# Loading an FFN's 16-bit weights with casting DMAs in place of casts on two engines

## The edit

Eight DMAs on GpSimd's queue read each fp32 weight tile and write it to SBUF as fp16. They are issued after `x_root(3)`, where the first three casts stood. The casts on GpSimd and ScalarE are gone. SyncE's queue loads the fp32 copy after everything else, on one semaphore; VectorE waits for it ahead of the loop that has the checks.

```diff
@@ SyncE
-            for k in range(KT):
-                if k == KT - 2:
-                    sp.dma_start(bias_g[:, :], bias.partition_broadcast(P)).then_inc(bias_in, 16)
-                sp.dma_start(w_raw[:, k, :], w_rows[k]).then_inc(w_in[k], 16)
+            sp.dma_start(bias_g[:, :], bias.partition_broadcast(P)).then_inc(bias_in, 16)
             for k in range(KH):
                 load_ctx(1, k)
...
             for t in range(TPB + 1, NT):
                 load_x(t)
+            for k in range(KT):
+                sp.dma_start(w_raw[:, k, :], w_rows[k]).then_inc(w_raw_in, 16)
@@ GpSimd
             x_root(3)
-            for k in range(3):
-                cast_w(k)
+            for k in range(KT):
+                pool.dma_start(w16[:, k, :], w_rows[k]).then_inc(w16_in[k], 16)
             y_root(0, 0)
-            cast_w(3)
-            cast_w(4)
-            cast_w(5)
@@ ScalarE
             keep_high(0)
-            cast_w(6)
-            cast_w(7)
             quantise_ctx(1, 0)
@@ VectorE
+            dve.wait_ge(w_raw_in, 16 * KT)
             with dve.Fori(LOOP.start + 2, LOOP.stop) as t:
@@ TensorE, first_ffn
-                    pe.wait_ge(w16_pool, k + 2)
+                    pe.wait_ge(w16_in[k], 16)
+                    pe.wait_ge(w16_in[k + 1], 16)
...
-                pe.wait_ge(w16_act, 2)
+                pe.wait_ge(w16_in[6], 16)
+                pe.wait_ge(w16_in[7], 16)
```

More of the change, by code:

```diff
@@ L119, in gated_quant_matmul_ffn_kernel @@
         ctx_in = [sem(f"ctx_in{i}") for i in range(KT)]
-        w_in = [sem(f"w_in{i}") for i in range(KT)]
+        w16_in = [sem(f"w16_in{i}") for i in range(KT)]
+        w_raw_in = sem("w_raw_in")
         out_written = sem("out_written")
@@ L132, in gated_quant_matmul_ffn_kernel @@
         ctx_u8_ready, ctx_q_pool, ctx_q_dve = sem("ctx_u8_ready"), sem("ctx_q_pool"), sem("ctx_q_dve")
-        w16_pool, w16_act = sem("w16_pool"), sem("w16_act")
         att_done, y_ready, y_stats_ready, y_mv_ready = sem("att_done"), sem("y_ready"), sem("y_stats_ready"), sem("y_mv_ready")
@@ L249, in centre_ctx @@
                                         ALU.mult).then_inc(ctx_q_pool, 1)
[L251 to L254, removed]
             def add_bias(t):
@@ L328, in quantise_ctx @@
                                      scale=inv2[:, :]).then_inc(ctx_u8_ready, 1)
-            def cast_w(k):
-                act.wait_ge(w_in[k], 16)
-                nc.scalar.copy(w16[:, k, :], w_raw[:, k, :]).then_inc(w16_act, 1)
             def keep_xT(t, s):
```

## The computation

```python
def fake_quant(x, s, z):
    return (jnp.clip(jnp.round(x / s + z), 0, 255) - z) * s

x = x + jnp.tanh(g_xattn[0]) * jnp.matmul(fake_quant(layernorm(x), s1, z1), fake_quant(ctx, s2, z2))
w = weight * weight_scale
x = x + jnp.tanh(g_ffn[0]) * (jnp.einsum('bsi,oi->bso', layernorm(x), w) + bias)
```

## Baseline

| what | before |
|---|---|
| timed runs | 123.34, 124.98, 125.1 us; median 124.98 |
| span of the profiled execution | 122.3 us |
| TensorE / VectorE busy | 103.9 us (85%) / 103.1 us (84%) |
| GpSimd / ScalarE busy | 56.2 us (46%) / 37.0 us (30%) |
| chain that ended last | VectorE 43%, TensorE 37%, issue 10%, DMA 4% |
| bytes read / written in HBM | 17.31 MB / 4.19 MB |

### One profiled run, no edit

The page is one execution under the profiler, slowest core; times in us unless marked ns, Lnnn a source line. Parts: engine busy times, 40 slices in busy tenths (PEclk is TensorE's granted clock), DMA queues, the critical chain, the costliest instruction groups (busy, mean ns, idle before and its releaser), DMA issues.

```text
span 122.3 us, 1939 instructions
## 1 busy us (share of the span) xinstructions
PE 103.9 (85%) x602; PEld 54.9 (45%) x602; DVE 103.1 (84%) x175; ACT 37.0 (30%) x43; POOL 56.2 (46%) x52
## 2 busy tenths in 40 slices
PE   3962768958889969979599997999999999999990
PEld 3951333413354434624164435444644464454570
DVE  0689979899999999999979979977976789979941
ACT  4035676703067089192060004100600060003000
POOL 3039063690593959989835024701910290057000
PEclk9999589999999999999999999999999999999999
DMA  3899999999999994022002200210040022002222
GB/s 127 241 416 420 411 410 410 410 409 413 407 405 410 407 362 184 0 86 91 0 0 86 86 0 0 101 70 0 15 152 5 0 80 95 0 0 86 90 108 67
DMA packets 7494, 21.58 MB, mean 176 GB/s; under 512 B 960, under 2 KB 1216, under 8 KB 7488
## 3 DMA queue, kind: packets, MB, share of 16 engines
q1 hardware_dynamic: 7488, 21.50, 45.2%
HBM read 17.31 MB, written 4.19 MB: 176 GB/s over the span
## 4 chain that ended last, share of the span: by engine, by line
DVE 43%; PE 37%; issue 10%; DMA 4%; POOL 2%; SPq 1%; DVEq 0%
PE ffn_bank L673 18%; PE att_bank L653 9%; DVE norm L452 7%; DVE x_stats L388 6%; DVE x_u L406 6%; DVE y_stats L441 4%; PE ffn_bank L689 4%; DVE y L431 4%; DMA y<-x 4%; DVE y L464 4%; PE yT_bank L648 3%; DVE x_q L412 3%; DVE n_lo L458 2%; DVE ctx_q L425 2%; POOL x_alpha L237 2%
## 5 line engine op out<-in xcount | busy, mean ns | idle before, releaser
L673 PE MATMUL ffn_bank<-w,n_hi 128*128 128x512 f16 x112 | 41.0, 379 | 1.9 <-DVE n_lo L458 1.9
L673 PE MATMUL ffn_bank<-w,n_lo 128*128 128x512 f16 x112 | 41.0, 379 | 0.0
L653 PE MATMUL att_bank<-ctx_q,aT 128*128 128x512 bf16 x96 | 23.8, 390 | 3.3 <-DVE ctx_q L425 2.0
L341 ACT CAST n_hi<-yT_bank 128x512 f16<-128x512 f32 (+1 forms) x16 | 8.7, 588 | 57.3 <-PE yT_bank L648 57.3
L258 POOL TENSOR_TENSOR y<-y,bias_g 128x1024 f32<-128x1024 f32 (+1 forms) x8 | 21.7, 2718 | 3.0 <-DVE norm L452 3.0
L242 POOL TENSOR_TENSOR y_alpha<-y_var,neg_half 128x1 f32<-128x1 f32 x8 | 4.4, 548 | 33.5 <-DVE y_var L435 33.5
L327 ACT ACTIVATE ctx_u<-ctx_raw,par,inv 128x1024 uint8<-128x1024 f32 x15 | 17.8, 1239 | 2.4 <-DMA ctx_raw<-ctx_kv 2.4
L673 PEld LDWEIGHTS ffn_bank<-w,n_hi 128*128 (+1 forms) x112 | 10.9, 98 | 15.1 <-DVE y L464 1.6
L673 PEld LDWEIGHTS ffn_bank<-w,n_lo 128*128 (+1 forms) x112 | 11.0, 98 | 12.2
L248 POOL TENSOR_SCALAR ctx_q<-ctx_u,nzero 128x1024 bf16<-128x1024 uint8 x12 | 15.3, 1278 | 1.8 <-ACT ctx_u L327 1.8
L653 PEld LDWEIGHTS att_bank<-ctx_q,aT 128*128 (+1 forms) x96 | 8.7, 99 | 15.8 <-DVE ctx_q L425 3.5
(11 more groups left out here) (54 smaller groups left out, 101.8 us busy)
## 6 DMA issues: line engine op xcount, KB each, us to landing
ctx_raw<-ctx_kv SPq DMA_DIRECT2D x16, 512.0 KB, 13.7
w_raw<-w_t SPq DMA_DIRECT2D x8, 512.0 KB, 15.1
out<-y SPq DMA_DIRECT2D x15, 256.0 KB, 2.0
y<-x SPq DMA_DIRECT2D x7, 512.0 KB, 15.5
y<-x SPq DMA_DIRECT2D x2, 256.0 KB, 2.8
bias_g<-bias SPq DMA_DIRECT2D x1, 512.0 KB, 15.3
out<-y SPq DMA_DIRECT2D x2, 128.0 KB, 1.9
par<-params SPq DMA_DIRECT2D x1, 3.5 KB, 4.0
```

The source lines that it names most:

```text
L653: last = nc.tensor.matmul(bank[:, half(h)], aT[:, t, k, :], ctx_q[:, k, half(h)], start=(k == 0), stop=(k == KT - 1))
L673: return nc.tensor.matmul(ffn_bank[:, half(h)], part[:, t, k, :], w16[:, k, half(h)], start=(part is n_hi and k == 0), stop=(part is n_lo ...
```

## Timing with the edit

Change in run time: +5.2%.

| | before | after |
|---|---|---|
| median of the timed runs | 124.16 us (123.12 to 125.1, 4 runs) | 129.88 us (129.53 to 131.39, 4 runs) |
| span of the profiled execution | 122.3 us | 128.1 us |
| VectorE busy / GpSimd busy | 103.1 / 56.2 us | 99.9 / 54.4 us |
| read from HBM | 17.31 MB | 21.50 MB |

The kernel became slower: ratio 1.0521, 95% interval 1.047 to 1.0573. Ratios, here and in the table of the experiments, compare undisturbed runs alone, while medians take all runs; one kernel there has no ratio, because three of its four runs were disturbed ones. The median before has one run more than the three that were known ahead (124.98 us).

What follows compares the result with a forecast made beforehand. The prediction took VectorE's chain of waits to bound the kernel up to 73 us, then TensorE's steady loop. Weight wait +3.7 us less 0.8 us given back made about +3 on 125.0: 128.0 us, range 124.0 to 131.0.

Steps and rivals of the forecast that it cites:

- That the casting queue gets half the bandwidth, 2.56 us a tile: GpSimd's casting queue beside SyncE's busy queue: given half, 205 GB/s, so 2.56 us for each 0.52 MB weight tile.
- The rival that the casting queue would get nearly all of the bandwidth: Weight loads at 1.3 us a tile, tile 7 at 35 us, nothing waits, 124.2 us; no separate chance given.
- That the tiles start at about 24.5 us and the last lands near 45: 16-bit weight tiles for the first FFN: tile 5 near 39.9, tile 7 near 45, 3.7 us after TensorE wants it.
- That the missing casts give back 0.8 us: VectorE's centrings at 25.02 us, beside three GpSimd casts, take 1.5 us each against 0.74; removing the casts returns 0.8 us.
- That the sum is 3.7 us of wait less 0.8 given back, about +3: Whole kernel: TensorE's weight wait of +3.7 us less 0.8 us from removed casts, about +3 us on 125.0.
- That a delay in the first FFN is carried to the end: First FFN row tile sits on the path that sets the end, so a delay there is carried to the end.
- That eight issues push the y_root by up to 2 us: GpSimd's eight DMA issues may delay the y_root at 31.91 by up to 2 us, hidden inside the weight wait.
- That the fp32 copy also competes: SyncE's queue, holding context, x and now the fp32 weights, shares bandwidth with the casting queue; no separate size given.

## Afterwards

### Why the direction was right and the size too small

**The main cause.** The eight casting DMAs put 4.2 MB more of reads on DMA engines that were already full, and on a second queue, which got half of the packets. From 28 to 34 us GpSimd's queue moved 330 packets and SyncE's 329, where SyncE's alone had moved 668. The 16-bit tiles came 2.57 us apart, TensorE waited 8.0 us for them in the first FFN, VectorE's first FFN eviction moved from 44.10 to 50.17 us, and the span grew by 5.8 us (medians 124.16 to 129.88 us). With SyncE's other loads held back until the 16-bit tiles had landed, and the same bytes read in all, the casting queue moved 665 packets in the same 6 us, nobody waited for weights, and the kernel took 121.43 to 122.68 us, where the kernel before took 123.7.

The Trainium skill, "DMA: Bandwidth & Descriptors", section "Queues, rings and completion order", says that a DMA engine takes turns between the queues that have work, a packet at a time. By that rule the trace's 330 to 329 is what two busy queues give, and the trace agrees; these counts don't show the order of the packets on one engine.

**That the casting queue gets half the bandwidth, 2.56 us a tile: right.** Measured 2.57 us (pairs of tiles 5.13 us apart). The half was assumed; no row had shown it. That it is the sharing, and not a slow casting queue, is shown by the 1.3 us a tile of the undisturbed queue. The rival that the casting queue would get nearly all of the bandwidth beside SyncE's loads didn't come true.

**That the tiles start at about 24.5 us and the last lands near 45: missed by 4 us.** The first casting DMA was issued at 22.71 us, 0.8 earlier than the cast whose place it took, but GpSimd's queue moved no packet before 26 us, 11 from 26 to 27 and 51 from 27 to 28, from where on it had its full half. From the first packet, at 26.7 us, to the last, at 48.6, the eight tiles took 21.9 us instead of the 20.5 that the sum had (in the last stretch, from 47 to 48 us, only 30 packets moved), and TensorE was released at 49.04. So 2.2 us of the miss lie ahead of the first packet, 1.4 in the tiles themselves and 0.5 behind the last packet. The term left out the way from the issue to the first packet above all: 4.0 us here, and 1.5 to 1.7 us in the runs where SyncE's loads were held back. Why the first packet comes later beside a full queue stays open.

**That the missing casts give back 0.8 us: too small.** The first FFN started 2.35 us earlier. The three casts had slowed a quantising of x and both centrings (VectorE's subtraction of the zero point from two tiles of quantised context): 1.23 to 0.88 us and 2.96 to 1.40, together 1.9 us. The prediction counted one centring, though its own rows showed two. (The centring of 0.74 us that it compared with did not have GpSimd idle all through, as GpSimd was on a 128x1 operation from 22.54 us; its length is that of the undisturbed ones all the same.) With three such casts put back into the kernel whose other loads were held back, they took 1.23 and 2.96 us again. The rest was there ahead of the casts: the quantising of x began 0.8 us earlier, 0.5 of it because the first x tile landed earlier in this execution; 0.3 us of it all was lost again before the first FFN. The gain adds up without the two casts on ScalarE, for which the prediction counted nothing. The Trainium skill, "SBUF — State Buffer", section "Who interferes with whom", says that GpSimd and some VectorE instructions exclude each other from a port pair for a whole instruction. The centring's step from 0.70 to 1.48 us beside casts of 1.31 us (3.93 / 3) agrees with that.

**That the sum is 3.7 us of wait less 0.8 given back, about +3: right in direction, half in size.** Measured were +5.7 us. Three terms were off. The weights came 4.0 us later than forecast (49.04 and not 45). The 0.8 us should not have been taken off: whatever TensorE gains before it waits for a load, it waits longer for that load. It would have wanted tiles 6 and 7 at 38.9 us (41.27 - 2.35) and got them 10 us later, but what counts is how much later it got them than before, 49.04 against 41.27, which is 7.8 us. And 1.7 us of that didn't reach VectorE's eviction: before the change its product had been done at 42.3 us (the last matmul's start at 41.92 and 0.38), and VectorE, busy with a norm and statistics, took it only at 44.10; after, it took it 0.1 us after the product. So the forecast's 2.9 (3.7 - 0.8), with + 4.0 + 0.8 - 1.7, gives the 6.07 us by which the eviction moved. Two errors made the sum too small and one made it too large, so that it is nearer than its largest error was luck.

**That a delay in the first FFN is carried to the end: right.** The delay was 6.07 us at 50 us and 5.8 us at the end. It has a second way behind the first FFN: ScalarE takes most of batch 1's context only after the copy of the transposed row tile 1, so it sat idle for 15.8 us, and from 51.5 to 61 us the chain runs through its quantising and through GpSimd, mostly its centring and its adding of the bias.

**That eight issues push the y_root by up to 2 us: no.** (The y_root is GpSimd's small operation behind the variance, for the scale of the layer norm.) The issues took 0.54 to 0.78 us each, the last one ended at 27.7 us, and GpSimd then waited 1.77 us for VectorE before it did the y_root at 29.43. Only with three casts put back ahead of the issues, which then ended at 32.4 us, did VectorE wait for the y_root, 0.6 us.

**That the fp32 copy also competes: only at the end.** Held back alone, it left 128.47 us; context and x kept SyncE's queue busy until about 44 us. Left at its old place, with the casting DMAs, the kernel took 129.6 to 131.9 us.

### What to carry to other kernels

A casting DMA in place of a cast buys engine time with DMA time: it reads the full fp32 bytes, here a second time, and here it took the DMA engines for about as long as a plain load. Before moving a load to another queue, look whether the queues are full in that stretch: here tiles that were needed soon came at half speed (2.57 us each instead of 1.3), and holding the queue beside them back turned a loss of 5.2% into a gain of 1 to 2%. Casts on GpSimd can cost VectorE time too (here three casts of 3.93 us cost it 1.9 us), so look at the length of VectorE's instructions beside them.

### What the runs showed of the hardware that was not expected

- A casting packet of 4 KB read and 2 KB written costs a DMA engine about what a plain 4 KB packet costs: 330 and 329 packets took 53.8% and 53.1% of the 16 engines. With such packets alone the GB/s column showed half, 204 GB/s, while the queue's share was 110%.
- TensorE's granted clock fell to 0.86 on average from 36 to 48 us. After two waits of over 3 us, four matmuls took 1.86 us (43.90) instead of 1.02 (38.77); single ones took up to 631 ns instead of 379. From 44 to 47 us the granted clock was 0.50, which is the lower of its two levels, 1.2 GHz. It cost nothing here, as TensorE waited another 1.56 us for the next pair.
